# Node work between two edge passes of a graph kernel, in groups of four tiles

### What is the reference?

```python
# third layer
agg = jax.ops.segment_max(h[src], dst, num_segments=n)      # -inf -> 0
x = x + (h + agg) @ W.T + b
# fourth layer
h = jnp.maximum(_layernorm(x, axis=-1), 0.0)
w1 = h @ W1; w2 = h @ W2; w3 = h @ W3
logits = w1[target] - w2[source] + d                        # d: encoded edge attributes
e = jnp.exp(logits - seg_max[target])
a = e / denom[target]
x = x + jax.ops.segment_sum(a * (w3[source] + d), target, num_segments=m)
```

### What was edited?

The node gathers of pass 5 come in six parts, into another buffer. The projection (rst) and the three products (w123) are interleaved by groups of four tiles in one order, shared by PE, ACT and DVE. The copies of the products out of PSUM move from DVE to ACT and take two tiles each. The scatter of a group starts when its products are copied, over 128 partitions; the three added rows of each tile go to spare rows of STARTS. The tables of pass 6 are written when the products of 3, 5 and 7 groups are copied. The w1 table is gone; the w1 row of the middle node is taken on PE by 25 products with a 0/1 column. The addition of the bias Lb moves ahead of pass 5. A semaphore h1_sb is renamed prod_sb and used for the products as well.

```diff
         T64 = dram("table64", (N_NODES, D))
-        W1T = dram("w1_table", (N_NODES, D))
         S128 = dram("states128", (EP + 1, 128))
...
         Q4 = dram("edge_scalars", (EP, 4))
-        STARTS = dram("w1_at_starts", (EP + N_NODES, D))
+        STARTS = dram("w1_at_starts", (EP + 2 * N_NODES + 3, D))
         KEEP = dram("keep_flags", (EP,), u8)
...
             w = 192 if p == 6 else WIDTH[p]
-            return (rows192 if p == 6 else rows)[:, 0:NT * w].rearrange("p (t w) -> p t w", t=NT)
+            return (rows192 if p == 6 else O if p == 5 else rows)[:, 0:NT * w].rearrange("p (t w) -> p t w", t=NT)
...
         third_of = (0, 0, 0, 1, 1, 2, 2)
-        z_base = (0, NG, NG + 3)
+        sixths = [(4 * i, 4) for i in range(5)] + [(20, 5)]
+        sixth_of = (0, 1, 2, 3, 4, 5, 5)
+        chain56 = [("rst", 0), ("rst", 1)] + [x for g in range(NG) for x in ([("rst", g + 2)] if g + 2 < NG else []) + [("w123", g)]]
+        at56 = {x: NG + i + 1 for i, x in enumerate(chain56)}
...
                     part = slice(t0, t0 + m)
-                    sp.wait_ge(tab_ready[kd], 3 * TPOS[p] + k + 1)
+                    if p == 6:
+                        sp.wait_ge(prod_sb[0], NG + (3, 5, 7)[k])
+                    else:
+                        sp.wait_ge(tab_ready[kd], 3 * TPOS[p] + k + 1)
                     sp.dma_start(node_view(TABLE[p], part), tab[0:NP, part, 0:w]).then_inc(tab_w[kd], 16)
...
                         sp.dma_start(node_view(T128A, part), rows_of(0)[:, part]).then_inc(tab_w[kd], 16)
-                        sp.dma_start(node_view(W1T, part), acc[0:NP, part]).then_inc(tab_w[kd], 16)
                 if p == 6:
...
                 ring = G6 if p == 6 else G
-                pool.wait_ge(tab_w[kd], 48 * (TPOS[p] + 1) + (96 if p == 6 else 0))
                 if p == 6:
...
                     pool.wait_ge(zeroed, 16 * TURNS)
-                    for t in range(NT):
-                        nc.gpsimd.indirect_dma_start(STARTS, bass.IndirectOffsetOnAxis(start_i[0:NP, t:t + 1], 0),
-                                                     acc[0:NP, t, :], None).then_inc(starts_w, 16)
-                    nc.gpsimd.indirect_dma_start(midw[:, 64:128], None, W1T,
-                                                 bass.IndirectOffsetOnAxis(midn[:], 0)).then_inc(mid_r, 16)
+                    for g, (t0, m) in enumerate(groups):
+                        pool.wait_ge(prod_sb[0], NG + g + 1)
+                        for t in range(t0, t0 + m):
+                            nc.gpsimd.indirect_dma_start(STARTS, bass.IndirectOffsetOnAxis(start_i[:, t:t + 1], 0),
+                                                         acc[:, t, :], None).then_inc(starts_w, 16)
+                pool.wait_ge(tab_w[kd], 48 * (TPOS[p] + 1) + (48 if p == 6 else 0))
                 pool.nop(nofuse=True)
...
                 dst_rows = all_rows_of(p)
-                for k, (t0, m) in enumerate(thirds):
+                for k, (t0, m) in enumerate(sixths if p == 5 else thirds):
                     for t in range(t0, t0 + m):
...
             picked_pass()
-            project(0, 1, D, h, LWT[:])
-            project(0, 2, D, h, W123[:])
+            def rst_and_w123():
+                for i, (what, g) in enumerate(chain56):
+                    t0, m = groups[g]
+                    n = NG + i
+                    bank, lhs, rhs = (0, zT, LWT[:]) if what == "rst" else (1, h1T, W123[:])
+                    pe.wait_ge(z_ready[0], n + 1)
+                    for t in range(m):
+                        last = nc.tensor.transpose(PS[0:D, bank, t * NP:(t + 1) * NP], h[0:NP, t0 + t, :], ident[0:NP, 0:NP])
+                    last.then_inc(z_tr[0], 1)
+                    pe.wait_ge(z_sb[0], n + 1)
+                    if what == "rst":
+                        if g >= 2:
+                            pe.wait_ge(mm_read[0], NG + g - 1)
+                    elif g >= 2:
+                        pe.wait_ge(prod_sb[0], NG + g - 1)
+                    for t in range(m):
+                        to = (PS[0:NP, 2 + g % 2, t * 64:(t + 1) * 64] if what == "rst" else
+                              PS[0:NP, 4 + 2 * (g % 2) + t // 2, (t % 2) * 192:(t % 2) * 192 + 192])
+                        last = nc.tensor.matmul(to, lhs[0:D, g % 2, t * NP:(t + 1) * NP], rhs, start=True, stop=True)
+                    last.then_inc(mm_done[0], 1)
+            rst_and_w123()
...
             b0 = NB * POS[6]
-            pe.wait_ge(mid_r, 16)
-            nc.tensor.matmul(PS[:, 6, 0:1], midw, ident[:, 0:1], start=True, stop=True).then_inc(mid_t, 1)
+            pe.wait_ge(prod_sb[0], 2 * NG)
+            for t in range(NT):
+                last = nc.tensor.matmul(PS[64:128, 6, 0:1], acc[0:NP, t, :], is_mid[0:NP, t:t + 1],
+                                        start=(t == 0), stop=(t == NT - 1))
+            last.then_inc(mid_t, 1)
...
             paired_turns(act, picked_turn)
-            take(0, 1, D, None)
-            std(6, var[0:NP], sd[0:NP], ln_var[0], ln_sd[0], eps[0:NP])
-            take(0, 2, D, None)
+            def take_products(g):
+                t0, m = groups[g]
+                act.wait_ge(mm_done[0], at56["w123", g])
+                for b in range(-(-m // 2)):
+                    part = slice(t0 + 2 * b, min(t0 + 2 * b + 2, t0 + m))
+                    n = min(2, m - 2 * b)
+                    o = PS[0:NP, 4 + 2 * (g % 2) + b, 0:n * 192].rearrange("p (t w) -> p t w", t=n)
+                    nc.scalar.copy(acc[0:NP, part], o[:, :, 0:64])
+                    nc.scalar.copy(rows_of(0)[:, part, 0:64], o[:, :, 128:192])
+                    nc.scalar.copy(rows_of(0)[:, part, 64:128], o[:, :, 64:128])
+                    last = nc.scalar.copy(tab[0:NP, part], o[:, :, 64:192])
+                last.then_inc(prod_sb[0], 1)
+            for i, (what, g) in enumerate(chain56):
+                t0, m = groups[g]
+                if what == "w123":
+                    std(6 + g, var[0:NP, t0:t0 + m], sd[0:NP, t0:t0 + m], ln_var[0], ln_sd[0], eps[0:NP])
+                act.wait_ge(z_tr[0], NG + i + 1)
+                if g >= 2:
+                    act.wait_ge(mm_done[0], at56[what, g - 2])
+                to = zT if what == "rst" else h1T
+                nc.scalar.copy(to[0:D, g % 2, 0:m * NP], PS[0:D, 0 if what == "rst" else 1, 0:m * NP]).then_inc(z_sb[0], 1)
+                if what == "rst" and g >= 3:
+                    take_products(g - 3)
+            for g in range(NG - 3, NG):
+                take_products(g)
             b0 = NB * POS[6]
...
+                deviations(kd, link, t0, m)
+                normalised(kd, k, link, t0, m)
+            def deviations(kd, link, t0, m):
                 part = slice(t0, t0 + m)
                 X, Hn, Sq = xs[0:NP, part], h[0:NP, part], sq[0:NP, part]
-                mu, va, de = mean[0:NP, part], var[0:NP, part], sd[0:NP, part]
+                mu, va = mean[0:NP, part], var[0:NP, part]
                 link(v.tensor_reduce(mu, X, AX.X, ALU.add))
...
                 TS(va, va, 1.0 / D, None, ALU.mult).then_inc(ln_var[kd], 1)
+            def normalised(kd, k, link, t0, m):
+                part = slice(t0, t0 + m)
+                Hn, de = h[0:NP, part], sd[0:NP, part]
                 dve.wait_ge(ln_sd[kd], k)
...
             link(TT(nt_b[0:NP], nt_b[0:NP], nt_a[0:NP], ALU.add))
+            link(TS(mean[:], nid[:], float(EP + N_NODES), None, ALU.add))
+            link(v.tensor_copy(start_i[:], mean[:]))
             link(v.tensor_copy(start_i[0:NP], nt_b[0:NP]))
+            link(v.tensor_copy(midn_f[:], midn[:]))
+            link(TS(is_mid[0:NP], nid[0:NP], midn_f[0:NP], None, ALU.is_equal))
             link(TT(dinv1[0:NP], sdegs[0:NP, :, 2], valid[0:NP], ALU.mult))
...
             def node_rows_in(p, k):
-                dve.wait_ge(node_rows[KIND[p]][k], 16 * thirds[k][1] * (POS[p] + 1))
+                if p in GENERAL:
+                    dve.wait_ge(node_rows[1][k], 16 * NT * (POS[p] + 1))
+                elif p == 5:
+                    dve.wait_ge(node_rows[0][k], 16 * sixths[k][1])
+                else:
+                    dve.wait_ge(node_rows[0][k], 16 * (sixths[k][1] + thirds[k][1]))
...
             v.tensor_copy(low, sq[0:NP]).then_inc(tab_split, 1)
+            Xb = xs[0:NP]
+            link(TT(Xb, Xb, Lb[0:NP].unsqueeze(1).to_broadcast([NP, NT, D]), ALU.add))
...
             picked_turn(TURNS - 1, 0, True)
-            for k, (t0, m) in enumerate(thirds):
-                node_rows_in(5, k)
+            def rst(g):
+                t0, m = groups[g]
+                if g == 0 or sixth_of[g] != sixth_of[g - 1]:
+                    node_rows_in(5, sixth_of[g])
                 H = h[0:NP, t0:t0 + m]
                 TT(H, H, rows_of(5)[:, t0:t0 + m], ALU.add).then_inc(z_ready[0], 1)
+            rst(0)
+            rst(1)
             for g, (t0, m) in enumerate(groups):
-                G0 = NG + g
-                dve.wait_ge(mm_done[0], G0 + 1)
```

(51 more changed lines are left out.)

### What does the profiler show before the change?

The page is one execution under the profiler, slowest core; times in us unless marked ns, Lnnn a source line. Parts: engine busy times, 40 slices in busy tenths (PEclk is TensorE's granted clock), DMA queues, the critical chain, the costliest instruction groups (busy, mean ns, idle before and its releaser), DMA issues. The chain is left out here.

```text
span 4425.7 us, 75416 instructions
## 1 busy us (share of the span) xinstructions
PE 3216.4 (73%) x21200; PEld 2302.1 (52%) x21200; DVE 2868.0 (65%) x6497; ACT 1880.4 (42%) x2327; POOL 2952.4 (67%) x3074
## 2 busy tenths in 40 slices
PE   0577777777677777777686999999736777777772
PEld 0344444444444444444486788888624555555551
DVE  8455555555555555555655788788525888888886
ACT  1466666666466666666660111111102333333331
POOL 5677777777477777777500777777627777777773
PEclk9755555555655555555588999999857888888886
DMA  3233332333222222222100333333215666666662
GB/s 67 88 90 92 90 94 88 90 92 90 60 64 66 64 64 66 65 66 64 51 1 15 80 89 85 85 91 86 67 43 145 188 186 187 185 185 187 188 185 86
DMA packets 416629, 428.60 MB, mean 97 GB/s; under 512 B 239707, under 2 KB 310174, under 8 KB 416454
## 3 DMA queue, kind: packets, MB, share of 16 engines
q0 software_dynamic: 98912, 179.43, 16.6%
q1 hardware_dynamic: 248418, 119.64, 9.9%
q10 hardware_dynamic: 69252, 128.93, 8.0%
HBM read 262.18 MB, written 165.50 MB: 97 GB/s over the span
## 5 line engine op out<-in xcount | busy, mean ns | idle before, releaser
L720 POOL DMA_INDIRECT Rg<-table,idx x2156 | 2073.9, 962 | 997.8 <-issue 978.4
L871 PE MATMUL PS<-Rg 128*64 128x40 f32 x6272 | 621.3, 306 | 180.2 <-DMA Rg<-table,idx 180.2
L871 PEld LDWEIGHTS PS<-Rg 128*64 128x64 f32 x6272 | 598.1, 222 | 228.4 <-issue 228.4
L720 POOL DMA_INDIRECT Z<-table128a,idx x392 | 369.8, 943 | 140.8 <-issue 131.8
L811 PE MATMUL PS<-rows,Z 125*128 125x192 bf16 x4900 | 428.0, 248 | 35.2 <-DVE Z L1791 35.2
L720 POOL DMA_INDIRECT Z<-table,idx x392 | 369.9, 944 | 119.5 <-issue 108.5
L811 PEld LDWEIGHTS PS<-rows,Z 125*128 125x128 bf16 x4900 | 405.1, 99 | 56.2 <-issue 55.3
L1508 DVE TENSOR_SCALAR hot_p<-cols,srow 128x125 bf16<-128x125 bf16 x784 | 216.9, 278 | 334.1 <-issue 334.1
L833 PEld LDWEIGHTS PS<-hot_q,hot_p 128*125 128x125 bf16 x784 | 104.7, 190 | 623.4 <-issue 623.4
L833 PE MATMUL PS<-hot_q,hot_p 128*125 128x200 bf16 x784 | 152.9, 339 | 353.8 <-DVE hot_q L1509 353.8
L1518 DVE TENSOR_TENSOR Z<-Z,PS 125x200 f32 x784 | 294.8, 376 | 156.8 <-PE PS L833 77.6
(11 more groups left out here) (295 smaller groups left out, 5859.7 us busy)
## 6 DMA issues: line engine op xcount, KB each, us to landing
states<-Z ACTq DMA_DIRECT2D x98, 768.0 KB
Rg<-table,idx POOLq DMA_INDIRECT x2156
w_at_starts<-acc SPq DMA_DIRECT2D x49, 512.0 KB, 2.9
encoded_attr<-Rg ACTq DMA_DIRECT2D x98, 256.0 KB
states<-Rg ACTq DMA_DIRECT2D x98, 256.0 KB
Z<-w_at_starts SPq DMA_DIRECT2D x196, 128.0 KB
Z<-encoded_attr SPq DMA_DIRECT2D x98, 256.0 KB
keep<-keep_flags SPq DMA_DIRECT2D x98, 128.0 KB
```

Source lines behind the costliest of these rows:

```text
L720: nc.gpsimd.indirect_dma_start(ring[:, s, to, 0:w], None, table, bass.IndirectOffsetOnAxis(idx[:, s, k:k + 1], 0)).then_inc(gathered[kd][s ...
L871: last = nc.tensor.matmul(PS[half, s, 0:WB], G[:, s, k, half], hotd[:, s, q, k, :], start=(k == 0), stop=(k == 7), skip_group_check=True)
```

### How long did it take before?

| what | us |
|---|---|
| measured time, median of 3 (lowest, highest) | 4424.8 (4422.34, 4426.86) |
| the profiled execution's own time; its span | 4427.9; 4425.7 |
| sum of the last part of the node gathers of pass 5 done | 3215.45 |
| last tile projected and added; normalisation done | 3226.70; 3238.98 |
| last product copied out of PSUM | 3265.5 |
| first table write issued; last one landed | 3254.10; 3294.84 |
| scatters, first issue to last | 3294.84 to 3330.44 |
| first gather of pass 6; first scan of pass 6 | 3333.22; 3348.72 |
| second scan of pass 6 (granted clock 0.64 from 3332 to 3360) | 3360.05 |
| 78 scans of pass 6 from 3500 to 4300 | one in 10.2 |
| granted clock from 3360 to 4300 | 0.88 |

### What happened to the run time?

The kernel now needs 1.4% less time.

| | before | after |
|---|---|---|
| measured time, median of 4 (us) | 4423.57 (4421.06 to 4426.86) | 4362.3 (4357.46 to 4366.06) |
| ratio, 95% interval | | 0.986 (0.9843 to 0.9878) |
| span of the profiled execution | 4425.7 | 4362.9 |
| first node gather of pass 5 | 3181.32 | 3184.85 |
| last product copied | 3265.5 | 3252.3 |

What follows compares the result with a forecast made beforehand. No engine is full where the change acts; phases wait for each other. The softmax pass starts 64 us earlier, about 3 us are given back: 61 us net, 4364 us, range 4350 to 4383.

Steps and rivals of the forecast that it cites:

- The scatters leave the path: Before the softmax pass: the 37 us of scatters behind the table writes run beside them instead, ending near 3265.
- Writes and scatters under the computation: Groups flow through the phases before the softmax pass; the first third of two tables goes out from about 3228, under compute.
- The computation itself: Node computation after the node gathers: last product copied near 3255, only 10 us before the earlier kernel's 3265.
- The first group: First group of the node computation, gathers starting at 3181.3 us: its products should leave PE near 3206.
- The loop over a group: Node computation: ScalarE's square root stands behind its copies, so steps from transposes to matmuls take 9.5 us per group.
- The fifth group's copies: Node computation: the fifth group's products are copied near 3252, after first products near 3206 and 9.5 us per group.
- The writes: Table writes of the 13 tiles left: 3,250 rows at 4.3 ns need 14 us and 2 to land, ending at 3268.
- The price ahead of the stretch: Bias addition ahead of the previous pass and a few small setup operations give back about 3 us.
- The start of the pass: Softmax pass starts near 3269 instead of 3333, 64 us earlier.
- The way to end slower: Softmax pass: 98 batches at 11.33 us under a low clock would cost 110 us, for 4474 us; slower given 0.02.

### Why was the prediction right: the gain lies behind the products?

Forecast were 4364 us with a range of 4350 to 4383; measured were 4362.3 us, against 4423.6 before (ratio 0.986, 0.9843 to 0.9878). The main cause of the gain is that the table writes and the scatters of the w1 rows no longer follow one another and the computation, but run beside both. The stretch from the first node gather of pass 5 to the first gather of pass 6 took 151.9 us before and 84.6 us after; 50.6 of the 67.3 us lie behind the last copied product.

Point by point:

- **The scatters leave the path.** Forecast was that the 37 us of scatters behind the writes go, since they run beside them. With nothing but the scatters moved to the last product, in the kernel before, the stretch fell by 30.3 us (kernel 4398.9 against 4423.8 us). With the scatters put back behind the writes in the changed kernel it rose by 30.0 us (kernel 4388.7). This is the largest single part. The forecast had the scatters end near 3265; the last was issued at 3260.75, since only nine of the 25 stood behind the fifth group's copies.
- **Writes and scatters under the computation.** With both held until the last product was copied the stretch rose by 17.3 us (kernel 4377.5). The forecast had the first 12 of the 25 tiles written from about 3228; it was 3230.3.
- **The computation itself: a mis-sized term.** Forecast was that from the first node gather to the last product copied it takes 10 us less; it took 67.5 us instead of 84.2, 16.7 less, of which 1.8 are the bias addition that moved ahead of pass 5. The first group was as forecast (25 us after the first gather). The loop over a group, estimated at 9.5 us because ScalarE's square root stands behind its copies, took 8.67 us: the order of the steps was right, but the copies of the products took 1.6 us rather than 2.0 and root with normalising 1.1 rather than 1.3, and the turn in which the last group has one tile only was shorter still (7.7 us). How much of this comes from the grouping and how much from moving the copies to ScalarE was not separated.
- **The fifth group's copies: a wait without a term.** Forecast were first products out of PE near 3206 and 9.5 us for each group, which puts the fifth group's products at 3244; they were to be copied near 3252, and no term stands for the 8 us between. The trace shows what lies there: the products left PE at 3243.6 and were copied from 3248.7 to 3250.25, since ScalarE's order puts these copies behind the transposed copies of the sixth and seventh groups. The wait of 5.1 us stands on the path to the last table writes. That an earlier place for these copies would bring the start of the pass forward by some us is an estimate from these rows; it was not tried.
- **The writes: a mis-sized term.** The forecast took 4.3 ns a row, 14 us for 3,250 rows, and 2 us to land, 16 in all. They took 18.0 us. The unit was wrong: with the third table written again, half more rows but a quarter more bytes, these writes took a quarter longer (22.5 us) and the stretch rose by 4.8 us, so they go by bytes. By bytes the 40.4 us of the 4.0 MB before make 16.8 us for these 1.66 MB, landing included, and 16.8 us were measured with no scatter beside them. The forecast's 14 was too low by 2.8, and its 2 us to land were already in the time it scaled from. The other 1.2 us are the scatters beside the writes, which the forecast had taken as free.
- **The price ahead of the stretch: a missed step.** The forecast gave back 3 us for the bias addition and the small setup operations. They cost nothing that can be seen. The last matmul of the window passes began 4.1 us later (2187.9 against 2183.8), in code that the change does not touch; the VectorE cast just ahead of the bias addition was 4.5 us later (2421.4 against 2416.9), and the first matmul of pass 5, behind the addition, was 4.5 us later too (2443.7 against 2439.2). The addition itself kept VectorE busy for 1.8 us. The first node gather started anywhere between 3174 and 3188 us in the seven profiles of kernels with the change or a part of it.
- **The start of the pass.** Forecast near 3269 us, measured 3269.45. It came out so closely because errors cancel: counted from the first node gather the fifth group's products were copied 5.3 us earlier than forecast and the writes took 2 us longer, and that first gather itself was 3.5 us later, which no run ties to the change.
- **The way to end slower**, a low granted clock in the softmax pass, did not happen: 0.89 against 0.88, and first to last scan 994.0 against 993.7 us. The gain made ahead of the pass came through to the end: the pass began 63.8 us earlier in the profiled execution, and its span is 62.8 us shorter.

Two smaller parts are the scatters over 128 partitions and the table that is no longer written, worth 2.5 and 4.8 us of the stretch by the runs that put them back. The scatters over 128 instead of 125 partitions are 5.2 us shorter in sum, but with 125 put back the stretch rose by 2.5 us only and the kernel not measurably (4363.4 us), since the pass waited for the writes. And it waited for them needlessly long: with each table write cut into 120 and 5 partitions the stretch fell by a further 6.8 us, to 77.8 us (kernel 4346.8 us against 4419.5), and the last scatter set the start of the pass.

### What carries over to other kernels?

Where a stretch is a row of phases with each engine idle in turn, first ask which phases need each other's data at all: the scatters needed the products, not the table writes behind which they waited, and moving one wait gave not quite half of the gain (30.3 of 67.3 us). Time phases by a stretch between two events near the change, as this one, where 5 us are seen; the whole kernel's medians did not show them. After such a change look up what the next stage now waits for last: "issue" ahead of the first gather hid a wait of 7.7 us for DMA writes. Then follow what that wait depends on back to its engine's order: here the fifth group's products lay finished for 5 us before ScalarE came to them.

### What did the runs show of the hardware?

Writes from SBUF to DRAM over 125 partitions ran at 109 GB/s with a DMA share of 0.36, with one other packet in that window. Cut into 120 and 5 partitions, the same bytes went at 181 GB/s and a share of 0.73 (203 GB/s and 0.82 with the scatters beside them), and writing was off the path. The Trainium skill states in DMA: Bandwidth & Descriptors, section on why a DMA increments its semaphore by 16, that a DMA runs on the largest number of engines up to 16 that divides the slowest dimension of both its sides; for 125 that makes 5 and for 120 it makes 15. The trace agrees by count: an uncut write ended with five packets of 4 bytes, and two uncut pairs against two cut ones gave 20 and 80 of them. The rate rose by a factor of 1.7 and not of three.

An indirect scatter over 125 partitions kept POOL busy for 1.18 us and one over 128 for 0.97 us, while a gather over 128 took 0.94 us. So with the three added rows of each tile the scatter was cheaper on POOL by a fifth. It was cheaper for the DMA engines too: 24 scatters over 125 partitions made 1,152 packets and held a DMA share of 11.8%, 24 over 128 partitions 768 packets and 7.1%, for 0.80 and 0.79 MB.

The writes of the last 13 tiles, from first issue to last landing, took 16.8 us alone, 18.0 us with nine scatters over 128 partitions beside them, and 20.2 us with nine over 125.

After a landing that POOL waited for, a scatter followed by 0.3 us; the first gather of the pass, the first in a loop, followed by 1.1 us in the kernel after and in three variants of it.
